# Attention on TensorE: three tokens that count up through a step in place of one take for each wait

## The edit

Waits for a bank, a slot or the value order no longer take the token down. Each waits for a count that is one higher than the last one on this token, with no instruction of its own behind it. The counts are constants of the program. Behind the first value set of a step the tokens of bank and value order are set back by as much as was passed since, behind the second one that of the slots. The takes of loads and of the accumulator stay.

```diff
@@ -791,6 +791,16 @@
                         pe.wait_ge(token, count)
                         pe.sem_inc(token, -count)
 
+                    passed = {t.name: 0 for t in (s_bank, s_slot, s_pv)}
+
+                    def take_next(token):
+                        passed[token.name] += 1
+                        pe.wait_ge(token, passed[token.name])
+
+                    def take_down(token):
+                        pe.sem_inc(token, -passed[token.name])
+                        passed[token.name] = 0
+
                     def past(done, count):
                         pe.wait_ge(done, count)
                         pe.sem_inc(s_pturn, 1)
@@ -861,7 +871,7 @@
                             if x == 1:
                                 past(s_row, ready(i + LEAD - 1))
                             else:
-                                take(s_slot, 1)
+                                take_next(s_slot)
 
                         def bank(kt):
                             if POS_LOG[kt] == POS_SHIFT + BANKS:
@@ -871,7 +881,7 @@
                                 if drains:
                                     past(s_oc, ready(i - LEAD))
                             else:
-                                take(s_bank, 1)
+                                take_next(s_bank)
 
                         for j in range(NQ):
                             first, q = j * QUAD, (j + 2) % NQ
@@ -889,7 +899,7 @@
                                 if n == 1:
                                     if has_values:
                                         if q > 0:
-                                            take(s_pv, 1)
+                                            take_next(s_pv)
                                         elif not begins:
                                             take(s_acc, 1)
                                         if p == (0 if q < 2 else 1):
@@ -899,14 +909,20 @@
                                 if item:
                                     max_part(x, p, 1)
                             if has_values:
-                                take(s_pv, 1)
+                                take_next(s_pv)
                                 values(1, q)
+                            if j == 0:
+                                take_down(s_bank)
+                                if has_values:
+                                    take_down(s_pv)
                             if j == 1:
-                                take(s_bank, 1)
+                                if more:
+                                    take_down(s_slot)
+                                take_next(s_bank)
                                 if follows:
                                     shift_rows(i + 1, 1 - p, bank_of(POS_SHIFT))
                             if j == 2:
-                                take(s_bank, 1)
+                                take_next(s_bank)
                                 if drains:
                                     out_rows(p, bank_of(POS_OUT))
 
@@ -930,10 +946,11 @@
                             step(t2 * 2 + p, p, t2, drains=True)
                     step(STEPS - 2, 0, STEPS // 2 - 1, drains=True, more=False)
                     step(STEPS - 1, 1, STEPS // 2 - 1, drains=True, more=False, follows=False)
-                    take(s_bank, BANKS)
+                    for _ in range(BANKS):
+                        take_next(s_bank)
                     for q in range(2, NQ):
                         for half in range(2):
-                            take(s_pv, 1)
+                            take_next(s_pv)
                             values(half, q)
                     out_rows(0, bank_of(ENTRIES))
                     take(s_acc, 1)
```

## The computation

```python
h = _layernorm(x, axis=-1) * (1 + ca) + sa
# attention with x = h, heads of width HD = 16, l = 2048
proj = jnp.einsum('bld,ed->ble', x, w_in)
k_, v_, q_ = (proj[..., :d], proj[..., d:2 * d], proj[..., 2 * d:])
logits = jnp.einsum('bhld,bhmd->bhlm', q, k) * scale + bias[None]
attn = jax.nn.softmax(logits, axis=-1)
out = jnp.einsum('bhlm,bhmd->bhld', attn, v)
# with x the block's own again
x = x + ga * out
h = _layernorm(x, axis=-1) * (1 + cb) + sb
x = x + gb * _L0_ffn_ref(h, L0_ffn_w_gate, L0_ffn_w_up, L0_ffn_w_down)
```

## Where the time went without the edit

| what | us |
|---|---|
| time, median of 3 runs (lowest, highest) | 4464.68 (4455.94, 4470.65) |
| the profiled execution's own time | 4481.45 |
| its span | 4479.7 |
| one step of the attention (from one output transpose, L849, at 2001.36 to the next at 2013.51) | 12.15 |
| busy from 2000 to 3000 us of the span: TensorE / its weight loads | 966.73 / 457.92 |
| the same for VectorE / ScalarE / GpSimd | 771.80 / 743.47 / 291.37 |
| granted TensorE clock in that stretch | 0.98 |

### One profiled run, no edit

The page is one execution under the profiler, slowest core; times in us unless marked ns, Lnnn a source line. Parts: engine busy times, 40 slices in busy tenths (PEclk is TensorE's granted clock), DMA queues, the critical chain, the costliest instruction groups (busy, mean ns, idle before and its releaser), DMA issues. The chain is left out here.

```text
span 4479.7 us, 174097 instructions
## 1 busy us (share of the span) xinstructions
PE 4036.1 (90%) x69912; PEld 2022.1 (45%) x69912; DVE 3424.8 (76%) x5890; ACT 2755.3 (62%) x5354; POOL 979.2 (22%) x2644
## 2 busy tenths in 40 slices
PE   2397899999999999999999999999999996788888
PEld 1164344444444444444444444444444442455555
DVE  6533777777787877777777877777777775999998
ACT  1154577777777777777777777777777774222222
POOL 0000123222222223232222222232323223000000
PEclk7598899999999999999999999999999998899999
DMA  3244122121212122222212121222222111000000
GB/s 100 61 158 153 41 51 62 46 61 44 61 45 60 47 58 54 51 58 50 60 44 62 44 61 45 59 53 54 56 50 61 45 45 51 9 13 13 13 14 14
DMA packets 391544, 238.25 MB, mean 53 GB/s; under 512 B 275426, under 2 KB 365922, under 8 KB 388962
## 3 DMA queue, kind: packets, MB, share of 16 engines
q0 software_dynamic: 146432, 116.42, 10.4%
q1 hardware_dynamic: 242418, 117.69, 9.7%
q10 hardware_dynamic: 2544, 2.76, 0.2%
HBM read 191.11 MB, written 44.64 MB: 53 GB/s over the span
## 5 line engine op out<-in xcount | busy, mean ns | idle before, releaser
L992 DVE CUSTOM_DVE_ANT_0 half_out<-p_max,sum_tab 128x1024 bf16<-128x1024 f32 x2048 | 2490.0, 1225 | 769.2 <-PE p_max L803 766.2
L969 ACT ACTIVATE probs<-p_log 128x512 f32<-128x512 f32 x4096 | 2223.8, 597 | 796.6 <-PE p_log L824 774.1
L834 PE MATMUL p_acc<-probs,v_st 64*32 64x512 f32 x16384 | 2178.3, 600 | 46.8 <-PEq L792 21.4
L815 PE MATMUL p_log<-q_log,k_log 50*32 50x512 f16 x16384 | 1627.8, 384 | 55.2 <-PEq L792 50.0
L824 PE MATMUL p_log<-bias_win,pick 64*32 64x512 f16 x16384 | 1629.1, 383 | 2.7 <-issue 2.7
L803 PE MATMUL p_max<-k_max,q_max 48*32 48x512 f16 x16384 | 1286.6, 385 | 43.2 <-PEq L792 34.8
L815 PEld LDWEIGHTS p_log<-q_log,k_log 50*32 50x32 f16 x16384 | 494.8, 90 | 874.1 <-issue 729.2
L834 PEld LDWEIGHTS p_acc<-probs,v_st 64*32 64x32 f32 x16384 | 441.0, 105 | 234.1 <-issue 170.7
L803 PEld LDWEIGHTS p_max<-k_max,q_max 48*32 48x32 f16 x16384 | 374.9, 89 | 215.5 <-issue 122.7
L824 PEld LDWEIGHTS p_log<-bias_win,pick 64*32 64x32 f16 x16384 | 425.7, 91 | 91.7 <-issue 23.4
L1047 POOL DMA_DIRECT2D q_log<-shiftT x256 | 163.4, 638 | 1019.5 <-ACT shiftT L960 1013.2
(11 more groups left out here) (131 smaller groups left out, 2922.5 us busy)
## 6 DMA issues: line engine op xcount, KB each, us to landing
bias_win<-g_scr POOLq DMA_DIRECT2D x256, 316.0 KB, 9.0
sum_tab<-g_sum_scr POOLq DMA_DIRECT2D x64, 496.0 KB, 4.9
q_scr<-part SPq DMA_DIRECT2D x32, 384.0 KB, 2.4
k_scr<-part SPq DMA_DIRECT2D x32, 384.0 KB, 2.7
k_max<-k_scr SPq DMA_DIRECT2D x128, 96.0 KB
q_max<-q_scr SPq DMA_DIRECT2D x256, 48.0 KB
k_log<-k_scr SPq DMA_DIRECT2D x256, 48.0 KB
q_log<-q_scr SPq DMA_DIRECT2D x256, 48.0 KB
```

The costliest lines, as they stand in the source:

```text
L815: nc.tensor.matmul(p_log[g * COLS:(g + 1) * COLS, bank_of(POS_LOG[kt]), :], k_log[LOG_SIDE:LOG_SIDE + rows, at:at + COLS], q_log[LOG_SIDE: ...
L834: last = nc.tensor.matmul(p_acc[g * VW:(g + 1) * VW, :], v_st[r * ROWS:(r + 1) * ROWS, kt, :], probs[r * ROWS:(r + 1) * ROWS, kt, :], star ...
L969: nc.scalar.activation(probs[:, kt, :], p_log[:, bank_of(POS_LOG[kt]), :], ACT.Exp).then_inc(s_bank, 1)
L992: nc.vector.tensor_tensor_reduce(out=half_out[:, x % 2, :], in0=p_max[:, x % 2, :], in1=sum_tab[:, h % 2, at:at + HW], scale=1.0, scalar=- ...
```

## Measured

The kernel now needs 2.9% less time.

| what | before | after |
|---|---|---|
| median time, us (lowest, highest) | 4460.61 (4455.94, 4470.65) | 4331.82 (4330.99, 4334.95) |
| ratio to before | | 0.971, 95% interval 0.969 to 0.9729 |
| span of the profiled execution, us | 4479.7 | 4333.2 |
| first to last output transpose, us | 508.9 to 3768.9 | 502.9 to 3622.2 |
| from the last one to the end, us | 710.8 | 711.0 |

The kernel became 129 us faster by the medians. The two profiled executions are 146.5 us apart, since that of before lies 20.8 us above its median and that of after 3.1. All of it lies in the attention: from the first to the last output transpose the trace has 3260.0 us before and 3119.3 after, 141 us less, and the first transpose comes 6 us earlier; the part behind is the same to 0.2 us, and so is the clock to 0.001.

What follows compares the result with a forecast made beforehand. TensorE was taken to set the attention's pace, busy 967 of 1000 us. Fourth tiles and lent banks gave up to 0.46 us a step, 0.30 after a third taken back: 256 x 0.30 = 77 us, forecast 4390 us, between 4315 and 4470.

Steps and rivals of the forecast that it cites:

- Faster, because an event behind a late token is bare: Fourth tile, four times a step: 0.05 us back for the bank, 0.04 for the slot; faster by over 0.3%: 0.74.
- An event costs 51 ns: TensorE's queue: each take is an event instruction of 51 ns; 27 fewer make 1.38 us of the queue a step.
- The slot's take delays the tile's own bias by 0.04 us: Fourth tile of a set: the bias starts 0.26 and not 0.22 us behind the product, the slot's take standing between.
- Most of the rest is hidden: TensorE's queue: most of the 1.38 us a step is hidden, since it runs ahead, above all under the value sets.
- The two lent banks give back up to 0.05 us each: Two lent banks of a step: 0.05 us each at most, within the total of up to 0.46 us.
- A third is taken back: ScalarE's own pace takes back a third of the up to 0.46 us, leaving 0.30 us a step.
- A wait on a matmul keeps its weights from loading ahead, 4526 us: Six late spots: a 0.09 us weight load is bare where 0.05 was saved, 61 us more; slower by over 0.3%: 0.13.

## Afterwards

### Why the prediction was right, and where its sum was not

- **Main cause, shown.** The 27 event instructions a step that left TensorE's queue held it for 0.11 to 0.15 us each. What of that stood behind a token that came late, or in a row with other events, delayed the array, and nearly all of the 129 us is made of that: 0.49 of the 0.52 us that a step gained, 0.20 behind late banks, 0.22 at two waits for the value order and 0.07 in a row of events. The gains of the tokens alone bear the split out. The numbers that show it: with one such event put back behind the bank's wait of each fourth tile, one that takes no token down, the product again started 0.14 us after the exponential's end and 0.31 us after the bias in front, as before the change, and not 0.06 and 0.22. With the banks, the slots or the value order counting up alone, the kernel gained 53, 13 and 58 us, or 0.21, 0.05 and 0.23 us a step.
- **"Faster, because an event behind a late token is bare": right.** The forecast was 4390 us, in a range from 4315 to 4470, and 4331.82 came: 129 us gained where 77 had been added up. Of the 0.52 us that a step gained, 0.20 lie where a fourth tile's bank comes late: 0.13 in set 0 (0.206 less the stacked events below) and 0.065 in set 3. Set 1's fourth tile gained 0.083 too, but was taken back. Forecast were four such tiles of 0.09 us, 0.36; in set 2 the fourth tile wasn't late, 0.22 us behind the bias in front both before and after. That the three late ones came to about 0.09 us each is luck: the forecast had 0.05 for the bank and 0.04 for the slot, and the bank brought all of it.
- **"An event costs 51 ns": mis-sized.** 51 ns is what its row shows. Two in a row start 151 ns apart, and the first weight load behind a single one starts 76 ns after it, the second another 33 ns later. The product of a late fourth tile gained 0.09 us (0.31 to 0.22 behind the bias in front) and not 0.05.
- **"The slot's take delays the tile's own bias by 0.04 us": a wrong step.** In the tile that the forecast was read from, the event between is another one, which the change keeps. In set 0 of the odd steps the distance from product to bias did fall, 0.259 to 0.226 us, but with the banks alone counting up it fell as much (0.225) and with the slots alone it didn't (0.264). In set 1, where a slot's take did stand there, it was 0.215 us before and 0.222 after.
- **"Most of the rest is hidden": wrong for two value waits and for a row of events.** In set 2 the first half of the values starts late, behind the accumulator's copy, so the second half waits for it, and the event behind that wait was bare: 0.085 us a step. In set 1 the event behind the wait for the value order delayed the first half of the values, on whose end ScalarE's exponentials and its copy of the accumulator hang, and TensorE waits for that copy in set 2: 0.13 us a step. The value order alone was worth 58 us, a little more than the 53 of the 16 bank waits. And at the start of every second step the slot's take stood behind those of queries and keys, 0.15 us each: with the slots alone counting up, set 0 of those steps went from 2.24 to 2.10 us, 0.07 us over all steps.
- **"The two lent banks give back up to 0.05 us each": wrong.** The stretches in front of them changed by 0.014 and 0.005 us. The array works off 0.86 us of values there, and an event behind them is hidden.
- **"A third is taken back": mis-sized.** That was 0.15 us a step, for ScalarE's own pace. What the change lost that way is the 0.083 us of set 1's fourth tile: from the first value half of set 1 to the bias of set 2's second tile the time is ScalarE's, 3.489 us before and 3.492 after. The terms above, 0.20, 0.085, 0.13 and 0.07, leave 0.03 us of gains in the other stretches. With four events put back behind the bank waits, the three sets where they were bare grew by 0.28 us and the step by 0.09, since the waits for the accumulator's copy and for loads shrank by most of the rest.
- **"A wait on a matmul keeps its weights from loading ahead, 4526 us": didn't come.** The weight load carries the wait now, and it starts 0.06 us after the exponential's end, the product within 0.01 us of it. The Trainium skill, "Perfetto Trace Analysis", section "Tensor Engine Instruction (MATMUL, LD_WEIGHTS)", puts a TensorE instruction's semaphore wait in a queue of its own, while the sequencer goes on to decode. The trace agrees as far as it goes: behind the waiting load of a product the maxima's loads start 0.01 us later, where they came 0.15 us later with a slot's take between.
- **What stays open.** Eight events a step behind the value sets cost 35 us by the medians and 17 in the execution that was profiled. In the latter the three stretches of values between sets were on time to 0.006 us; the loss lies at the edge of the step and in set 0 behind it, 0.05 and 0.06 us, where event instructions were already stacked and TensorE waits for loads, and how it splits between the two wasn't tried. The other half is in no trace. Open too is which of the 0.13 us at set 1's first value half is the event's own time: no run put that one event back alone.

### What to carry to other kernels

A semaphore instruction costs its queue the distance to the next one's start, not its row: in TensorE's queue here up to 0.15 us against 0.05. Count them on the engine that sets the pace, put the waits on the work itself, and take counts down where the engine still has work to do. That work is finite: about 0.9 us of it here hid five such instructions and not nine. This matmul stream lost 0.1 us at each late wait with no idle time on the page; read it from the starts, ask which of two chains ends last before a gain is counted, and compare the same position of the loop in two traces.

### What the runs showed of the hardware that was not expected

- An event instruction in TensorE's queue is shown with 51 ns, and the next event starts 151 ns behind it (median of 1586 pairs before the change, least distance 150 ns; 6028 pairs with 28 events a step more, the same median, one pair at 111 ns and all others at 150 or more).
- With 28 events a step more the kernel took 4606.36 us, more than the kernel before at 4464.92 with about as many events: 275 us for 7168 events, 38 ns each, though each row of seven began while the array was still working off a value half. Seven and those behind them outlast that work, and 0.44 us are lost at the end of set 0 of each odd step.
- Where events are removed, another wait can grow by as much: with the slots alone counting up, set 0 became 0.06 us shorter and set 3 0.09 us longer, since the stretch with the wait for a load of values in one step of four grew from 0.61 to 0.90 us. The edge of the step gave 0.06 us, and 13 us were left in all.
